# RWKV time mix with an MLP on 8 cores: decay product and G's mix moved ahead of K, both MLP weight scalings moved forward

## The chip, the cores and the metric

One Trainium2 chip with 8 cores on two dies (cores 0 to 3, 4 to 7). Every core runs the same program on its own share of the batch (2 of 16 sequences); no data pass between cores. The metric is the device time in microseconds of the slowest core.

## What is computed

A layer norm of x (16 x 512 tokens x 256 channels, f32), then x + attention + MLP of the normed tokens. The reference, cut:

```python
xx = shifted(x) - x
m = tanh((x + xx*maa_x) @ maa_w1).reshape(.., 5, 32); m = einsum(m, maa_w2)   # five mixes w k v r g
xw, xk, xv, xr, xg = (x + xx*(maa_f + m_f) for f in "wkvrg")
r, k, v = xr @ W_r, xk @ W_k, xv @ W_v
g = silu(xg @ W_g)
w = time_decay + tanh(xw @ decay_w1) @ decay_w2
wdec = exp(-exp(w))                                   # 16 heads of 16 channels
y_t = r_t (S + u k_t v_t^T);  S = S*wdec_t + k_t v_t^T   # scan over tokens
attn = (group_norm(y) * g) @ W_o
w1, w2 = ((q - 128) * scales by groups of 128 rows)   # int32 to f32, 256x1024 and 1024x256
mlp = n + 0.5 * (silu(layer_norm(n) @ w1 + b1) @ w2 + b2)   # n: the normed x
out = n + attn + mlp
```

## The kernel before

A core's 1024 tokens are cut into 4 units of 256 tokens (`UNITS`, numbered 0 to 3; two units to a sequence). Channels lie on the 128 partitions in two halves. For each unit the same chain runs: normalise and transpose (`xn`), the rank-32 mix products (`rank`, `mixes`), the five mixed inputs (`mixed`), the projections V, K, R, G (`project`), the decay in two products (`decay_rank`, then `decay_out`), the scan, the group norm and gate, the output product, and beside it the MLP (`z_turn`, `mlp_in`, `mlp_silu`).

The scan is done without a loop over tokens: `levels` (L1178 ff.) on DVE multiplies r, k and the decay together within blocks of 8 tokens, in three levels, and gives PE the inputs for `scores`; `rises` are the block sums on PE, copied by ACT (`odd_rises`, L926) and added by DVE (`even_rises`, L1275); `grows` (L918, ACT) spreads the block decays; `scan` (L1284, DVE) runs over the 32 blocks; `times_r` (L1294, DVE) writes `z_buf`, which PE sums into y (`sum_y`, L626).

The order is written out by hand: each engine has one list of calls in program order (PE from L698, ACT from L983, DVE from L1353, GpSimd and SP shorter ones), and an engine does nothing out of that order. Engines wait for each other by semaphores. All PE results but y go through 7 PSUM banks (`ring`), taken in turn by the table `tiles()` (L61 ff.): tile n lies in bank n modulo 7, may be filled when tile n - 7 has been copied out, and the position in the table is also the count that waits compare with. So a table that names tiles in another order has to go with PE, ACT and DVE lists in that order.

Places that the change touches:

- PE, unit 0: `project(0, K_, "k")` is the K product (L462); `decay_out(0)` makes the second decay product (`dw`, L532) and, interleaved with it, G's mix product (`mg`, L528) from one tanh (`tdh`, L859).
- ACT, unit 0: `keys` (L886, L888) copies K out twice; `mix(0, G_)` (L854) copies G's mix out; `decays` (L866, L870) takes the two exponentials; `receptances` (L895) copies R.
- DVE, unit 0: `scale_mix` and `add_early` (L1171, L1176) make a mixed input from the copied mix; `levels(0)` starts with L1186 and ends with L1215; `scale_fc1` (L1129) scales the first MLP weights, 128x2048 integers, in the buffer `y1[1]`. ACT then rounds them (L1005, `fc_hi`) and DVE takes the rest (L1135, `fc_lo`). The integers and scales come by two DMAs that SP issues as its last loads at the start (L363, L364).
- DVE, the loop `for s in range(1, UNITS - 1)`: in its first turn (s = 1) `scale_fc2` (L1140) scales the second MLP weights (`fc_sb`), behind `group_norm` (L1333) and `gate` (L1341) of unit 0. PE's `output(0, 0)` needs them: 16 products with these weights (L655, `output_mlp`), then 4 with W_o (L661, `output_mix`), which need the gated y.

```python
def output_mlp(q, t):
    ...
    if q == 0 and t == 0:
        pe.wait_ge(tail_ready, 1)
        pe.wait_ge(fc2_ready, 1)
...
def mix_products(out, q, t):
    pe.wait_ge(yg_ready, q + 1 + (t if q == UNITS - 1 else 0))
```

Of the kernel before, what the change touches and what calls it, by code (L numbers as in the profile page):

```python
# [52 lines left out]
MIXES = ["mv", "mw", "mk", "mr"]  # L53
# [7 lines left out]
def tiles():  # L61

    def of(u, *names):
        return [(name, u) for name in names]

    last = UNITS - 1
    order = of(0, "xn", "w1", *MIXES, "v", "td") + of(1, "xn") + of(0, "k", "mg", "dw", "r")
    order += of(1, "w1") + of(0, "g") + of(1, *MIXES) + of(2, "xn") + of(0, *SCORES, "kt", "vt", "z")
    order += of(1, "v", "td") + of(0, *RISES) + of(1, "k", "mg", "dw", "r")
    order += of(0, FCS[0]) + of(1, "g") + of(0, *FCS[1:3]) + of(2, "w1") + of(0, FCS[3]) + of(1, "z", *SCORES)  # L70
    for s in range(1, last):
        n, q = s + 1, s - 1
        order += of(s, "kt", "vt") + of(n, *MIXES) + of(s, FCS[0]) + of(q, "var") + of(s, FCS[1], *RISES, FCS[2])
        if n < last:
            order += of(n + 1, "xn")
        order += of(s, FCS[3]) + of(n, "v", "td", "k") + of(q, "rstd") + of(n, "mg", "dw", "r", "g")
        order += of(q, *OUTS) + of(n, "z")
        if n < last:
            order += of(n + 1, "w1")
        order += of(n, *SCORES)  # L80
    s, q = last, last - 1
    order += of(s, "kt", "vt", FCS[0]) + of(q, "var") + of(s, *RISES, *FCS[1:]) + of(q, "rstd")
    return order + of(q, *OUTS) + of(s, "var", "rstd")
# [23 lines left out]
def time_mix_and_mlp(nc, x, vectors, time_maa_w1, time_maa_w2, decay_w1, decay_w2, w_proj, w_o,  # L107
                     fc1_q, fc1_s, fc2_q, fc2_s, fc2_b, out):
    ctx = ExitStack()
    with ctx:  # L110
# [345 lines left out]
        def _(pe):  # L456
# [25 lines left out]
            def xn_turn(n):  # L482
                pe.wait_ge(norm_ready, n + 1)
                transpose_in("xn", n, xn_tok)
# [35 lines left out]
            def decay_out(n):  # L520

                drained(pe, "td", n)
                if n == 0:
                    pe.wait_ge(g_padded, 1)
                bank_free(pe, AT["dw", n])
                bank_free(pe, AT["mg", n])
                for a in range(CT):
                    gate_mix = nc.tensor.matmul(bank("mg", n)[:, half(a)], w2g_sb[TD:, half_w(a)], tdh[TD:],  # L528
                                                start=True, stop=True)
                    if a == CT - 1:  # L530
                        gate_mix.then_inc(tile_filled, 1)
                    last = nc.tensor.matmul(bank("dw", n)[:, half(a)], dw2_sb[:, half_w(a)], tdh[0:TD],  # L532
                                            start=True, stop=True)
                last.then_inc(tile_filled, 1)

            def project(n, f, name):

                mixed_up(pe, n, f)
                if n == 0:
                    pe.wait_ge(proj_loaded[WEIGHT_OF[f]], 16)  # L540
                    if f == V_:
                        pe.wait_ge(wv_centred, 1)
                w = wp_sb[WEIGHT_OF[f]]
                fill(name, n, [p for a in range(CT) for p in sum_of(half(a), [
                    (w[:, c, half_w(a)], mixed[f][:, c]) for c in range(CT)])])
# [160 lines left out]
            project(0, V_, "v")  # L706
            decay_rank(0)
            xn_turn(1)
            project(0, K_, "k")
            decay_out(0)  # L710
            project(0, R_, "r")
            rank(1)
            project(0, G_, "g")
# [83 lines left out]
        def _(act):  # L797
# [63 lines left out]
            def decays(n):  # L861

                filled("dw", n)
                need(act, levelled, n * LEVELS)
                for a in range(CT):
                    last = activation(d_sb[:, a * TU:(a + 1) * TU], pair("dw", n)[:, a], ACT.Exp,  # L866
                                      bias=vec[:, TDEC + a:TDEC + a + 1])
                last.then_inc(act_drained, 1)
                drained(act, "dw", n)
                activation(d_sb[:], d_sb[:], ACT.Exp, scale=-1.0).then_inc(decay_ready, 1)  # L870
# [8 lines left out]
            def keys(n):  # L879

                filled("k", n)
                if n > 0:
                    act.wait_ge(tile_filled, after("sc0", n - 1))
                if n >= 2:
                    act.wait_ge(tile_filled, after("kt", n - 2))
                activation(rk[n % 2][:, 1], pair("k", n), ACT.Copy)  # L886
                for a in range(CT):
                    last = activation(e0[:, a], pair("k", n)[:, a], ACT.Copy, scale=vec[:, FAAAA + a:FAAAA + a + 1])  # L888
                last.then_inc(act_drained, 1)

            def receptances(n):
                filled("r", n)
                if n >= 2:
                    act.wait_ge(z_done, (n - 1) * GROUPS)
                activation(rk[n % 2][:, 0], pair("r", n), ACT.Copy).then_inc(act_drained, 1)  # L895
# [18 lines left out]
            def grows(u):  # L914

                act.wait_ge(levelled, (u + 1) * LEVELS)
                need(act, scan_done, u)
                activation(grow[:, :, 1:].rearrange("p (v a) i -> p v a i", a=CT),  # L918
                           d8[:, :, :].unsqueeze(1).to_broadcast([P, K, CT, BLOCKS]), ACT.Copy).then_inc(grow_ready, 1)

            def odd_rises(u):

                act.wait_ge(start_free, u + 1)
                for r in range(STRIPES):
                    filled(RISES[r], u)
                    activation(risen(r), bank(RISES[r], u)[:, TU:].rearrange("p (l t i) -> p l t i", t=TT, i=HERE),  # L926
                               ACT.Copy, scale=parity[:, 1:2]).then_inc(odd_in, 1)
# [64 lines left out]
            values(0)  # L992
            decay_rank(0)
            xn(1)
            keys(0)
            mix(0, G_)
            decays(0)
            receptances(0)
            rank(1)
            normalise(2)  # L1000
# [7 lines left out]
            keys_by_token(0)  # L1008
            values_by_token(0)
            z(0)  # L1010
            grows(0)

            values(1)
            decay_rank(1)
            odd_rises(0)
            keys(1)
            mix(1, G_)
            decays(1)
# [63 lines left out]
        def _(dve):  # L1082
# [44 lines left out]
            def scale_fc1():  # L1127
                dve.wait_ge(fc1_loaded, 32)
                nc.vector.scalar_tensor_tensor(fc1, fc1.bitcast(I32), -128.0, sc1, ALU.add, ALU.mult).then_inc(fc1_scaled, 1)  # L1129
# [43 lines left out]
            def add_early(n, f):  # L1173
                dve.wait_ge(mix_scaled, n * COUNT + order(f))
                m = mixed[f][:, :, :]
                tt(m, m, xnT[:, :, tok(n, 1)], ALU.add).then_inc(g_mixed if f == G_ else mix_ready, 1)  # L1176
# [82 lines left out]
            def carry_over(u):  # L1259

                if u > 0:
                    dve.wait_ge(z_done, u * GROUPS)
                if first_half(u):
                    nc.vector.memset(start[:, :, 0:1], 0.0).then_inc(start_free, 1)
                else:
                    nc.vector.tensor_copy(start[:, :, 0], start[:, :, BLOCKS]).then_inc(start_free, 1)
# [61 lines left out]
            def group_norm(q):  # L1328
                dve.wait_ge(tile_filled, after("rstd", q))
                rstd = bank("rstd", q)[:, 0:TU]  # L1330
                for a in range(CT):
                    y = y_sb[q % 2][:, a]
                    last = nc.vector.scalar_tensor_tensor(y, y, vec[:, GNG + a:GNG + a + 1], rstd, ALU.mult, ALU.mult)  # L1333
                last.then_inc(dve_drained, 1)
# [48 lines left out]
            scale_mix(0, G_)  # L1383
            add_early(0, G_)
            carry_over(0)
            levels(0)
            scale_fc1()
            scale_mix(1, V_)
            add_early(1, V_)
            scale_mix(1, W_)  # L1390
# [21 lines left out]
            for s in range(1, UNITS - 1):  # L1412
                n, q = s + 1, s - 1
                inside_first(s)
                if s == 1:
                    y_out(q)
                inside_last(s)
                for f in MIX_ORDER[:-1]:
                    scale_mix(n, f)
                inverse(q)  # L1420
                even_rises(s)
                scan(s)
                for g in range(GROUPS):
                    times_r(s, g)
                scale_mix(n, G_)
                add_early(n, G_)
                group_norm(q)
                gate(q)
                carry_over(s + 1)
                if s == 1:  # L1430
                    scale_fc2()
                if n + 1 < UNITS:
                    shift(n + 1)
                    mix_rank(n + 1)
                levels(n)
                y_out(s)
                residual(q)
                add_out(q)
                split_z(n)
# [70 lines left out]
```

## Time and profile before

| | us |
|---|---|
| median of 3 runs | 196.11 (195.37 to 196.39) |
| the profiled execution | 195.79 |
| its span, core 0, the slowest | 194.0 |
| spans of the other cores | 190.0 to 192.1 |
| PE busy, core 0 | 170.8 (88%) |
| DVE busy | 156.1 (80%) |
| ACT busy | 113.9 (59%) |
| GpSimd busy | 27.1 (14%) |

The span goes from a core's first to its last instruction; the time is 1.79 us longer than the longest span. Times in the views are microseconds from the span's start. PE's busy time counts pipelined matmuls and says little of how far it is from its peak. What matters below is which engine stands still, at which instruction, and who ended that wait. The share of the whole span is an average over stages: DVE runs nearly without a hole from 26 to 67 us, PE from 100 us on.

### The profile page before, as it was taken

To read this page: it belongs to the slowest core of one execution; us is meant where nothing else is said; L and a number is where in the kernel's file an instruction comes from. 1 tells how busy PE (TensorE), PEld (TensorE's weight loads), DVE (VectorE), ACT (ScalarE), POOL (GpSimd) and SP (SyncE) were. 2 spreads that over 40 slices of the span, in tenths; PEclk is the share of its full clock that TensorE was granted. 3 is DMA by queue.
4 is the path that set the end of the run, shared out by engine and by line. 5 is a ranking of instruction groups with operands and counts; after the bars stand their busy time and mean duration, and the time that the engine had idled before them with its cause. 6 is when DMAs were issued, how large, how long until landed. Compare 5 with 4: busy or idle time off the path is not lost. (4 is left out here: it accounts for less than half of the span.)

```text
span 194.0 us, 4026 instructions; the slowest of 8 cores (190.0 to 194.0 us)
## 1 busy us (share of the span) xinstructions
PE 170.8 (88%) x1602; PEld 128.0 (66%) x1602; DVE 156.1 (80%) x264; ACT 113.9 (59%) x229; POOL 27.1 (14%) x63
## 2 busy tenths in 40 slices
PE   7656999399699299997969999997999999999994
PEld 6435685367686067975547769865587699675972
DVE  4379879999999998699999549799997299994512
ACT  3326598799955619887860149986861379910100
POOL 2559640000000000810000000900000000000000
PEclk9975998889999958999997999999999999999999
DMA  4899980000000000590000010680000100000101
GB/s 114 226 275 322 310 234 0 2 3 0 3 0 0 0 3 0 81 140 3 0 0 2 0 59 0 94 129 0 0 0 0 57 0 3 0 3 0 58 1 54
DMA packets 8435, 10.57 MB, mean 54 GB/s; under 512 B 896, under 2 KB 7904, under 8 KB 8160
## 3 DMA queue, kind: packets, MB, share of 16 engines
q1 hardware_dynamic: 6240, 8.21, 14.6%
q0 software_dynamic: 2176, 2.10, 7.6%
q8 instruction: 13, 0.21, 0.4%
q14 instruction: 6, 0.05, 0.1%
HBM read 7.16 MB, written 1.05 MB: 42 GB/s over the span
## 5 line engine op out<-in xcount | busy, mean ns | idle before, releaser
L1294 DVE TENSOR_TENSOR z_buf<-start,rk 128x2048 f32<-128x2048 f32 x16 | 35.8, 2286 | 0.1
L655 PE MATMUL ring<-fc_sb,y 128*128 128x256 f32 x128 | 31.2, 399 | 1.9 <-DVE fc_sb L1140 1.9
L655 PEld LDWEIGHTS ring<-fc_sb,y 128*128 128x128 f32 x128 | 24.9, 199 | 7.4 <-issue 3.9
L626 PE MATMUL y_ps<-z_buf,gather 128*32 128x256 f32 x256 | 18.7, 413 | 4.9 <-DVE z_buf L1294 4.9
L434 POOL DMA_DIRECT2D mixed<-xnT x8 | 10.0, 1983 | 89.4 <-DVE mixed L1171 89.4
L462 PE MATMUL ring<-hT_hi,fc_hi 128*128 128x256 f32 x64 | 19.4, 303 | 0.0
L462 PE MATMUL ring<-hT_lo,fc_hi 128*128 128x256 f32 x64 | 18.0, 282 | 0.0
L462 PE MATMUL ring<-hT_hi,fc_lo 128*128 128x256 f32 x64 | 18.0, 281 | 0.0
L854 ACT ACTIVATE mixed<-ring,vec 128x256 f32<-128x256 f32 x40 | 15.6, 499 | 1.7 <-PE ring L502 1.7
L626 PEld LDWEIGHTS y_ps<-z_buf,gather 128*32 128x32 f32 x256 | 7.0, 115 | 14.0 <-DVE z_buf L1294 7.2
L969 ACT ACTIVATE y<-ring,vec 128x256 f32<-128x256 f32 x32 | 13.3, 499 | 4.4 <-PE ring L462 4.4
L1171 DVE TENSOR_TENSOR mixed<-mixed,xx 128x512 f32<-128x512 f32 x20 | 13.5, 687 | 2.8 <-ACT mixed L854 2.7
L462 PEld LDWEIGHTS ring<-hT_hi,fc_hi 128*128 128x128 f32 x64 | 12.1, 189 | 2.2 <-issue 1.7
L462 PEld LDWEIGHTS ring<-hT_lo,fc_hi 128*128 128x128 f32 x64 | 12.1, 189 | 0.1
L462 PEld LDWEIGHTS ring<-hT_hi,fc_lo 128*128 128x128 f32 x64 | 12.0, 188 | 0.0
L462 PE MATMUL ring<-mixed,wv_sb 128*128 128x256 f32 x32 | 9.8, 459 | 2.4 <-DVE mixed L1176 2.4
L557 PE MATMUL ring<-e,head_ones 128*64 128x256 f32 (+2 forms) x64 | 9.7, 431 | 1.5 <-DVE e L1208 1.5
L1275 DVE SCALAR_TENSOR_TENSOR start<-ring,parity,start 128x128 f32<-128x128 f32 x32 | 8.6, 342 | 2.8 <-ACT start L926 2.7
L910 ACT ACTIVATE vx<-ring,here 128x512 f32<-128x512 f32 x16 | 9.7, 690 | 1.7 <-PE ring L581 1.7
L462 PEld LDWEIGHTS ring<-mixed,wv_sb 128*128 128x128 f32 x32 | 7.1, 232 | 4.2 <-DVE mixed L1176 3.1
L1284 DVE TENSOR_TENSOR_SCAN start<-grow,start 128x1056 f32<-128x1056 f32 x4 | 9.4, 2358 | 0.4
L462 PE MATMUL ring<-mixed,wg_sb 128*128 128x256 f32 x32 | 7.9, 390 | 1.5 <-DVE mixed L1176 1.5
(149 smaller groups left out, 357.1 us busy)
## 6 DMA issues: line engine op xcount, KB each, us to landing
mixed<-xnT POOLq DMA_DIRECT2D x8, 256.0 KB, 6.1
y<-fc_q SPq DMA_DIRECT2D x1, 1024.0 KB, 11.3
y<-fc_s SPq DMA_DIRECT2D x1, 1024.0 KB, 13.2
fc_sb<-fc_q SPq DMA_DIRECT2D x1, 1024.0 KB, 14.0
sc<-fc_s SPq DMA_DIRECT2D x1, 1024.0 KB, 12.8
out<-resid SPq DMA_DIRECT2D x3, 256.0 KB, 2.5
x_sb<-x SPq DMA_DIRECT2D x2, 256.0 KB, 3.6
x_sb<-x SPq DMA_DIRECT2D x1, 512.0 KB, 8.8
```

Source lines behind the costliest of these rows:

```text
L434: nc.gpsimd.dma_start(mixed[f][:, :, :], xnT[:, :, tok(n, 1)], accum_op=ALU.add).then_inc(mix_added[f], 16)
L462: last = nc.tensor.matmul(ring[0:rows, AT[name, u] % RING, part], w, m, start=start, stop=stop)
L557: last = nc.tensor.matmul(ring[rows, AT[name, n] % RING, at:at + width], head_ones[:], e[:, a], start=True, stop=True)
L626: last = nc.tensor.matmul(y_ps[rows, g // 2], gather[:, k], z[:, i * 2 + lo, a], start=(k == 0), stop=(k == STRIPES - 1))
L655: nc.tensor.matmul(out, y1[q % 2][:, f, t * P:(t + 1) * P], fc2_sb[:, f], start=(f == 0), stop=False)
L854: last = activation(mixed[f][:, a], pair(TILE_OF[f], n)[:, a], ACT.Identity, bias=vec[:, k:k + 1])
L910: last = activation(vx[:, i].rearrange("p t c -> p (t c)"), bank("vt", u), ACT.Copy, scale=here[:, i:i + 1])
L969: last = activation(y1[u % 2][:, f + k], pair(f"fc{f}", u)[:, k], ACT.Silu, bias=vec[:, FC1B + f + k:FC1B + f + k + 1])
L1171: tt(m, m, xx[n % 2][:, :, :], ALU.mult).then_inc(mix_scaled, 1)
L1275: last = nc.vector.scalar_tensor_tensor(s, own[:, :, t], parity[:, 0:1], s, ALU.mult, ALU.add)
L1284: nc.vector.tensor_tensor_scan(s, grow[:, :, :].rearrange("p l i -> p (l i)"), s, 0.0, ALU.mult, ALU.add).then_inc(scan_done, 1)
L1294: tt(z_of(u, g)[:, :, :, :], start[:, g * lanes:(g + 1) * lanes, 0:BLOCKS].unsqueeze(3).to_broadcast([P, lanes, BLOCKS, STEP]), rk[u % 2][ ...
```

## The change

Five moves, nothing added or taken away. On PE `decay_out(0)` goes ahead of K's product of unit 0, and the table of tiles follows. On ACT the copy of G's mix and the decay's exponentials of unit 0 go ahead of K's copies, and `grows(0)` goes behind `odd_rises(0)`. On DVE `scale_fc1` goes ahead of `levels(0)`, and `scale_fc2` ahead of unit 0's group norm and gate.

```diff
--- before.py
+++ after.py
@@ -64,7 +64,7 @@
         return [(name, u) for name in names]
 
     last = UNITS - 1
-    order = of(0, "xn", "w1", *MIXES, "v", "td") + of(1, "xn") + of(0, "k", "mg", "dw", "r")
+    order = of(0, "xn", "w1", *MIXES, "v", "td") + of(1, "xn") + of(0, "mg", "dw", "k", "r")
     order += of(1, "w1") + of(0, "g") + of(1, *MIXES) + of(2, "xn") + of(0, *SCORES, "kt", "vt", "z")
     order += of(1, "v", "td") + of(0, *RISES) + of(1, "k", "mg", "dw", "r")
     order += of(0, FCS[0]) + of(1, "g") + of(0, *FCS[1:3]) + of(2, "w1") + of(0, FCS[3]) + of(1, "z", *SCORES)
@@ -706,8 +706,8 @@
             project(0, V_, "v")
             decay_rank(0)
             xn_turn(1)
+            decay_out(0)
             project(0, K_, "k")
-            decay_out(0)
             project(0, R_, "r")
             rank(1)
             project(0, G_, "g")
@@ -992,9 +992,9 @@
             values(0)
             decay_rank(0)
             xn(1)
-            keys(0)
             mix(0, G_)
             decays(0)
+            keys(0)
             receptances(0)
             rank(1)
             normalise(2)
@@ -1008,11 +1008,10 @@
             keys_by_token(0)
             values_by_token(0)
             z(0)
-            grows(0)
-
             values(1)
             decay_rank(1)
             odd_rises(0)
+            grows(0)
             keys(1)
             mix(1, G_)
             decays(1)
@@ -1383,8 +1382,8 @@
             scale_mix(0, G_)
             add_early(0, G_)
             carry_over(0)
+            scale_fc1()
             levels(0)
-            scale_fc1()
             scale_mix(1, V_)
             add_early(1, V_)
             scale_mix(1, W_)
@@ -1424,11 +1423,11 @@
                     times_r(s, g)
                 scale_mix(n, G_)
                 add_early(n, G_)
+                if s == 1:
+                    scale_fc2()
                 group_norm(q)
                 gate(q)
                 carry_over(s + 1)
-                if s == 1:
-                    scale_fc2()
                 if n + 1 < UNITS:
                     shift(n + 1)
                     mix_rank(n + 1)
```

On PE, unit 0, between the transposes of unit 1's tokens (L478) and R's product (`wr_sb`); `tdh` is the tanh, `w2g_sb` and `dw_sb` are the weights of G's mix and of the decay, `wk_sb` K's:

```order
 L478 MATMUL ring<-ident,xn_tok 128x128 x4
+L528 MATMUL ring<-tdh,w2g_sb 128x256
+L532 MATMUL ring<-tdh,dw_sb 128x256
+L528 MATMUL ring<-tdh,w2g_sb 128x256
+L532 MATMUL ring<-tdh,dw_sb 128x256
 L462 MATMUL ring<-mixed,wk_sb 128x256 x4
-L528 MATMUL ring<-tdh,w2g_sb 128x256
-L532 MATMUL ring<-tdh,dw_sb 128x256
-L528 MATMUL ring<-tdh,w2g_sb 128x256
-L532 MATMUL ring<-tdh,dw_sb 128x256
 L462 MATMUL ring<-mixed,wr_sb 128x256 x4
```

The four decay rows moved past K's row; the rows around them stayed. (One f32 row of this list shows as two matmuls in the trace.)

On ACT, unit 0, behind the tanh (L859) and the copy of unit 1's transposed tokens (L830); L886 and L888 are K's copies, L854 G's mix, L866 and L870 the exponentials, L895 R's copy:

```order
 L859 ACTIVATE tdh<-ring 128x256
 L830 ACTIVATE xnT<-ring 128x2x256
-L886 ACTIVATE rk<-ring 128x512
-L888 ACTIVATE e<-ring,vec 128x256 x2
 L854 ACTIVATE mixed<-ring,vec 128x256 x2
 L866 ACTIVATE d_sb<-ring,vec 128x256 x2
 L870 ACTIVATE d_sb<-d_sb 128x512
+L886 ACTIVATE rk<-ring 128x512
+L888 ACTIVATE e<-ring,vec 128x256 x2
 L895 ACTIVATE rk<-ring 128x512
```

K's two rows moved behind the exponentials.

On DVE, loop turn s = 1, from unit 2's mix of G (L1171, L1176) to the shift of unit 3 (L1118); L1333 is the group norm, L1341 the gate, L1140 `scale_fc2`. Before:

```order
102 L1176 TENSOR_TENSOR mixed<-mixed,xnT 128x512
103 L1333 SCALAR_TENSOR_TENSOR y_sb<-y_sb,vec,ring 128x256 x2
104 L1341 SCALAR_TENSOR_TENSOR y_sb<-y_sb,vec,g_sb 128x256 x2
105 L1264 MEMSET start 128x32
106 L1140 SCALAR_TENSOR_TENSOR fc_sb<-fc_sb,sc 128x2048
107 L1118 TENSOR_TENSOR xx<-xnT 128x512
```

And now (the changed file is one line shorter, so its line numbers there are one less):

```order
102 L1175 TENSOR_TENSOR mixed<-mixed,xnT 128x512
103 L1139 SCALAR_TENSOR_TENSOR fc_sb<-fc_sb,sc 128x2048
104 L1332 SCALAR_TENSOR_TENSOR y_sb<-y_sb,vec,ring 128x256 x2
105 L1340 SCALAR_TENSOR_TENSOR y_sb<-y_sb,vec,g_sb 128x256 x2
106 L1263 MEMSET start 128x32
107 L1117 TENSOR_TENSOR xx<-xnT 128x512
```

The scaling moved past the group norm and the gate. `scale_fc1` moves in the same way from row 42, behind the ten rows of `levels(0)`, to row 32, ahead of them.

## Rows read from the trace of the kernel before

**Rows 1.** Spans: core, us from first to last instruction, mean granted clock of TensorE
```profile
core 0: 194.0 us, clock 0.940
...
core 4: 192.1 us, clock 0.957
```

**Rows 2.** Busy time of each engine in two stretches, core 0
```profile
26.00:67.00 41.00, 33.96 (x344) 24.00 (x342) 39.66 (x60) 33.53 (x66) 0.84 (x4) 0.93 0.06 14
...
100.00:116.00 16.00, 15.37 (x83) 11.47 (x84) 10.59 (x20) 4.14 (x9) 0.00 (x0) 0.89 0.06 18
```

**Rows 3.** Timeline of DVE, core 0: start, us, instruction, [idle before, releaser]
```profile
22.62 0.88 DVE L1164 SCALAR_TENSOR_TENSOR xxx<-xx,vec,xnT 128x256 f32<-128x256 f32 x2
25.09 0.70 DVE L1171 TENSOR_TENSOR mixed<-mixed,xx 128x512 f32<-128x512 f32 x1 [1.58 <-ACT mixed L854]
...
26.96 0.69 DVE L1186 TENSOR_TENSOR e<-e,rk 128x512 f32<-128x512 f32 x1 [0.39 <-ACT rk L895]
...
32.71 2.28 DVE L1129 SCALAR_TENSOR_TENSOR y<-y,y 128x2048 f32<-128x2048 int32 x1
34.92 0.69 DVE L1171 TENSOR_TENSOR mixed<-mixed,xx 128x512 f32<-128x512 f32 x1
...
46.03 2.15 DVE L1275 SCALAR_TENSOR_TENSOR start<-ring,parity,start 128x128 f32<-128x128 f32 x8
```

**Rows 4.** Timeline of ACT, core 0
```profile
20.69 0.39 ACT L859 ACTIVATE tdh<-ring 128x256 f32<-128x256 f32 x1 [0.43 <-PE ring L516]
...
24.20 0.85 ACT L854 ACTIVATE mixed<-ring,vec 128x256 f32<-128x256 f32 x2
...
27.13 1.08 ACT L809 ACTIVATE xn_tok<-x_sb,ln 128x256 f32<-128x256 f32 x2
...
35.03 1.91 ACT L1005 ACTIVATE fc_hi<-y 128x2048 fp32r<-128x2048 f32 x1 [1.99 <-DVE y L1129]
...
42.86 1.11 ACT L918 ACTIVATE grow<-d 128x1024 f32<-128x1024 f32 x1
...
44.55 1.72 ACT L926 ACTIVATE start<-ring,parity 128x256 f32<-128x256 f32 x4
```

**Rows 5.** Timeline of PE, core 0: K, the first decay product, R
```profile
21.07 1.89 PE L462 MATMUL ring<-mixed,wk_sb 128*128 128x256 f32 x8
22.89 0.48 PE L528 MATMUL ring<-tdh,w2g_sb 64*128 64x256 f32 x1
...
23.95 1.99 PE L462 MATMUL ring<-mixed,wr_sb 128*128 128x256 f32 x8
```

**Rows 6.** Core 6: issue of the first weights' scales, and us from issue to landing
```profile
8.55 0.99 SPq L364 DMA_DIRECT2D y<-fc_s  x1
...
y<-fc_s SPq DMA_DIRECT2D x1, 1024.0 KB, 15.0
```

**Rows 7.** Timeline of PE, core 0: the third sum of y of unit 0
```profile
67.92 1.94 PE L626 MATMUL y_ps<-z_buf,gather 128*32 128x256 f32 x16 [1.96 <-DVE z_buf L1294]
```

**Rows 8.** Timeline of DVE, core 0, loop turn s = 1
```profile
96.38 0.86 DVE L1333 SCALAR_TENSOR_TENSOR y_sb<-y_sb,vec,ring 128x256 f32<-128x256 f32 x2
...
98.11 2.26 DVE L1140 SCALAR_TENSOR_TENSOR fc_sb<-fc_sb,sc 128x2048 f32<-128x2048 int32 x1
...
114.82 0.69 DVE L1125 TENSOR_TENSOR hT_lo<-hT,hT_hi 128x512 fp32r<-128x512 f32 x1 [1.98 <-ACT hT_hi L840]
```

**Rows 9.** Core 0: PE's timeline; granted clock by 40 slices of 4.85 us, in tenths
```profile
96.71 1.99 PE L462 MATMUL ring<-mixed,wg_sb 128*128 128x256 f32 x8
100.63 5.38 PE L655 MATMUL ring<-fc_sb,y 128*128 128x256 f32 x16 [1.92 <-DVE fc_sb L1140]
...
PEclk9975998889999958999997999999999999999999
```

**Rows 10.** Timeline of PE, core 4: the same products
```profile
100.14 3.69 PE L655 MATMUL ring<-fc_sb,y 128*128 128x256 f32 x16 [1.47 <-DVE fc_sb L1140]
```

**Rows 11.** Timeline of GpSimd, core 0: the power of unit 2's and 3's variances
```profile
22.73 1.25 POOL L422 TENSOR_TENSOR ln<-ln,minus_half 128x4 f32<-128x4 f32 x1
```

## Prediction

> **What bounds the kernel now.** I read the core spans first: core 0 ends last, at 194.0 us, core 4 at 192.1 [rows 1]. The profiled execution took 195.79 us, 1.79 us more than that span; the median of the runs, 196.11 us, is 0.32 us above it. Then the stretches: between 26 and 67 us DVE is busy for 39.66 of 41 us, so there DVE sets the pace; between 100 and 116 us it is PE, 15.37 of 16 us [rows 2]. So a change of order can help in two ways: by filling DVE's idle time ahead of 67 us, or PE's around 100 us. The timelines show both holes. On DVE: 1.58 us at 25.09, waiting for ACT's copy of G's mix, and 0.39 us at 26.96, waiting for r; then comes `levels(0)` up to 32.71 and only behind it `scale_fc1`, 2.21 us from start to next start (32.71 to 34.92) [rows 3]. ACT has meanwhile finished unit 1's mixes and waits 1.99 us for that scaling before it rounds the weights at 35.03 [rows 4].
>
> **Part 1: decay's second product and G's mix ahead of K.** Nothing is added; the same instructions change places. PE can take the eight decay products when ACT's tanh is done, at 20.69 + 0.39 = 21.08; K starts today at 21.07, so PE loses at most 0.1 us. The products took 23.95 - 22.89 = 1.06 us, so they end near 22.2 and K's follow; R's end where they do now, as the same work lies ahead of them [rows 4, 5]. ACT's copy of G's mix (0.85 us, at 24.20 today, behind K's copies) runs from 22.2 to 23.05. DVE is free at 22.62 + 0.88 = 23.50 and no longer waits: 1.58 us won. K's copies now come behind the decay's two exponentials, and they must be there, with r, when `levels(0)` starts; r was the later of the two and does not move.
>
> **Part 2: first MLP weights scaled ahead of the levels.** DVE's work from 25.09 up to the 0.39 us wait lasts 26.96 - 0.39 - 25.09 = 1.48 us, so it now ends at 23.50 + 1.48 = 24.98. There `scale_fc1` starts, if its data are in SBUF. Its later load is issued at 8.55 on core 6 and takes 15.0 us, so it lands at 23.55, the latest of the eight cores [rows 6]. The scaling fills 24.98 to 27.19, and hides the 0.39 us. `levels(0)` starts 0.23 us later than now, takes 26.96 to 32.71 as before, and ends at 32.94. Unit 1's mixes, now at 34.92, start there: **1.97 us earlier**, which is 1.58 + 0.39, as DVE's work is the same. ACT rounds the weights at 33.04 with no wait, so the z tokens, PE's transposes and V of unit 1 come about 2 us earlier too.
>
> What is late next: `even_rises(0)` on DVE (46.03 now, 44.06 then) needs ACT's odd rises (44.55, 1.72 us for four). These move with ACT by 1.99 us or more, since `grows(0)`, ahead of them at 42.86 with 1.11 us, goes behind them. That costs nothing: the odd rises end by 44.55 + 1.72 - 1.99 = 44.3 and the copy by 45.4, and the scan that needs it comes behind the even rises, at 46.03 + 2.15 - 1.97 = 46.2 [rows 3, 4]. On the way to 67 us, PE is released by DVE (1.96 us for `z_buf` at 67.92) [rows 7], so PE, and everything behind it, moves with DVE. I take 1.97 us for parts 1 and 2; the bounds are 0 (some other wait takes the whole) and 1.97 plus 0.2 for better PE overlap.
>
> **Part 3: second MLP weights ahead of the group norm.** Now group norm and gate run from 96.38, `scale_fc2` from 98.11 to 100.37 [rows 8]. PE ends G's products at 96.71 + 1.99 = 98.70 and stands for 1.92 us until the weights are there [rows 9]. Swapped, the scaling runs from 96.38 to 98.6 and PE goes on at 98.7: **1.92 us won** on core 0, 1.47 on core 4 [rows 9, 10]. Behind the scaling wait group norm and gate (98.11 - 96.38 = 1.73 us), which end near 100.35 instead of 98.1. PE needs them only for the mix product, after 16 products of the MLP that take 3.69 us on core 4: 102.4, so 2 us of slack. DVE's work behind them starts at the same 100.3. PE is the bound in this stretch, and DVE's next two stalls are on it: at 114.82 it still waits for ACT's copy of the transposed z [rows 8]. So the gain goes through.
>
> **The clock behind the stall.** On core 0 those 16 products took 5.38 us, on core 4 3.69 us; the granted clock on core 0 is 0.7 in the slice from 101.9 to 106.7, part of it at 1.2 and part at 2.4 GHz, and 0.9 or more in every slice behind it [rows 9, 10]. This fall comes right behind PE's 1.92 us of standing. Core 4, which stood for 1.47, did not have it. With the wait gone I count it as won: 5.38 - 3.69 = 1.69 us, on core 0 alone. The Trainium skill (TensorE: Matmul & The Clock Gate, Part 1: The HAM clock gate) says that the gate's window runs freely, so that where the clock changes differs from run to run. By that rule the 1.69 us may only land at another wait or on another core, and the time would be that of the first rival.
>
> **Sum.** Core 0: 194.0 - 1.97 - 1.92 - 1.69 = 188.4. Core 4: 192.1 - 1.97 - 1.47 = 188.7, now the slowest. That is 5.3 us less span; 188.7 + 1.79 = 190.5 against the profiled execution's 195.79, and 0.3 more, as the median lies above it: **190.8 us**.
>
> **Rivals.**
> 1. *The clock falls elsewhere.* There are other waits of PE left (1.96 us at 67.92) [rows 7], and one slow core of eight is enough. Such a core would again lose what core 0 lost, 1.7 us: 192.5. For it: the slice from 67.9 to 72.8 on core 0, behind that wait, has 0.5. Against it: from 77.6 on, the one slice under 0.9 is that behind the wait that goes [rows 9].
> 2. *GpSimd is held by a busier DVE.* Its L422 took 1.25 us from 22.73, beside DVE's work up to 23.50, and ended at 23.98 [rows 11]; it feeds ACT's normalisation of unit 2's tokens at 27.13 [rows 4]. DVE now works on from 23.50 to 27.19 without a hole. If L422 is held until 27.19, ACT starts at some 27.8, 0.7 us later, and with it the odd rises that DVE needs near 44: 191.5. For it: L422's length. Against it: DVE still pauses at each semaphore between its instructions. The Trainium skill (SBUF — State Buffer, SBUF: two separate sides) calls the pair of SBUF ports that both engines use an exclusive lock, held for a whole instruction of DVE with two SBUF inputs; the 1.25 us agrees with that.
> 3. *Parts 1 and 2 are lost to another wait*, for example K's copies arriving late at `levels(0)`, or odd rises with PE at 1.2 GHz. DVE then waits where it now works: 190.8 + 1.97 = 192.7. The margins above (0.3 to 2 us) speak against the whole being lost.
> 4. *Part 3 is lost*: the mix product waits as long for the gate as PE did for the weights. Then 196.11 - 1.97 = 194.1. The 2 us of slack speak against it.
> 5. *The other side: slower.* `scale_fc1` now stands in DVE's queue ahead of `levels(0)` and so ahead of unit 0's scores. If its data land later than 24.98, every us is DVE's, and DVE is the bound. From a landing at 30.3 the whole gain is gone; at 32.0 the time would be 190.8 + 7.0 = 197.8. The load shares the DMA engines with the second weights. Against it: 23.55 was the latest landing.
> 6. *Nothing changes*, 196.1: the order is fixed by program text here, so only a bound that I do not see could do that.
>
> **Chances.** Forecast 0.60 (its own range 189.6 to 191.6); clock 0.18; GpSimd 0.08; parts 1 and 2 lost 0.07; part 3 lost 0.03; no change 0.02; slower 0.02. A difference of 0.5%, 1.0 us, is about what a measurement of this kernel can tell from none. All cases but the last two are faster by more: faster 0.96, same 0.02, slower 0.02. The range reaches down to 189.6, 1.2 us under the forecast (the 0.2 us of overlap, and a chip whose slowest core is 1 us nearer to the others), and up to 193.2, past the clock case and the loss of parts 1 and 2 with 0.5 us for what each is off.
>
> **What would show it.** Right: DVE without idle time from 23.5 to 72 us; `scale_fc1` near 25; ACT's rounding near 33 with no wait; DVE's mixes of unit 1 near 33; PE's 16 products right behind G's, in about 3.7 us on every core; the mix product not waiting for the gate; from there to the end the same length as now. Wrong: DVE waiting for a DMA ahead of `scale_fc1`; `levels(0)` waiting for K; DVE waiting at the odd rises near 44 us; a PE wait of 1.5 us or more at the mix product; a core whose clock falls in a stretch where PE is the bound.

## The result and the profile after

The changed kernel took **190.59 us** (median of 4 executions, 190.25 to 190.92); the kernel before, 196.01 (4 executions). The ratio is 0.973, 95% interval 0.969 to 0.976: 5.4 us faster, where 190.8 was forecast. In part of the executions of most kernels, pairs of cores ran at a granted clock near 0.81 (from 30 to 40 us on, where a trace shows it); these cores are left out of the mean spans below, and such executions, with a few in which one die as a whole ran longer at a lower clock, out of the times and ratios, which leaves two runs with none.

The profiled execution took 190.92 us. Its core spans, against [rows 1]:

```profile
core 0: 187.3 us, clock 0.961
...
core 4: 187.7 us, clock 0.973
core 5: 188.0 us, clock 0.973
...
core 7: 189.1 us, clock 0.964
```

DVE's timeline on core 0, against [rows 3]:

```profile
22.61 0.88 DVE L1163 SCALAR_TENSOR_TENSOR xxx<-xx,vec,xnT 128x256 f32<-128x256 f32 x2
23.40 0.68 DVE L1170 TENSOR_TENSOR mixed<-mixed,xx 128x512 f32<-128x512 f32 x1
24.12 0.69 DVE L1175 TENSOR_TENSOR mixed<-mixed,xnT 128x512 f32<-128x512 f32 x1
24.77 2.25 DVE L1128 SCALAR_TENSOR_TENSOR y<-y,y 128x2048 f32<-128x2048 int32 x1
26.95 0.68 DVE L1185 TENSOR_TENSOR e<-e,rk 128x512 f32<-128x512 f32 x1
...
32.68 0.69 DVE L1170 TENSOR_TENSOR mixed<-mixed,xx 128x512 f32<-128x512 f32 x1
...
43.79 2.15 DVE L1274 SCALAR_TENSOR_TENSOR start<-ring,parity,start 128x128 f32<-128x128 f32 x8
46.03 2.36 DVE L1283 TENSOR_TENSOR_SCAN start<-grow,start 128x1056 f32<-128x1056 f32 x1
...
78.15 2.16 DVE L1274 SCALAR_TENSOR_TENSOR start<-ring,parity,start 128x128 f32<-128x128 f32 x8 [1.08 <-ACT start L926]
...
92.94 2.28 DVE L1139 SCALAR_TENSOR_TENSOR fc_sb<-fc_sb,sc 128x2048 f32<-128x2048 int32 x1
95.14 0.86 DVE L1332 SCALAR_TENSOR_TENSOR y_sb<-y_sb,vec,ring 128x256 f32<-128x256 f32 x2
```

Both holes of [rows 3] are closed: no bracket, so no idle time before an instruction, stands from 23.40 to 46.03. The levels start where they did (26.95, before 26.96), with the first scaling already behind them. ACT's timeline, against [rows 4], shows G's mix at 22.30, straight behind the decay's products, and the rounding without its wait of 1.99 us:

```profile
22.30 0.84 ACT L854 ACTIVATE mixed<-ring,vec 128x256 f32<-128x256 f32 x2 [0.46 <-PE ring L532]
...
32.84 1.97 ACT L1005 ACTIVATE fc_hi<-y 128x2048 fp32r<-128x2048 f32 x1
```

PE's output products on core 0, against [rows 9]; the same two numbers, 0.21 and 3.69, stand on all eight cores:

```profile
95.48 3.69 PE L655 MATMUL ring<-fc_sb,y 128*128 128x256 f32 x16 [0.21 <-DVE fc_sb L1139]
```

The time of a core splits into five stages at these starts, read from the same timelines: unit 1's mix input (L1164, now L1163), the scan of unit 0 (L1284, L1283), the second unit's even rises (L1275, L1274), PE's output products (L655), and last the start of DVE's last instruction:

| stage | before, core 0 | before, core 4 | after, core 0 | after, core 5 | after, core 7 |
|---|---|---|---|---|---|
| to the mix input | 22.62 | 23.31 | 22.61 | 22.27 | 24.50 |
| to the scan | 25.65 | 25.63 | 23.42 | 23.43 | 23.44 |
| to the even rises | 33.32 | 32.17 | 32.12 | 33.19 | 32.16 |
| to the output products | 19.04 | 19.03 | 17.33 | 17.33 | 17.33 |
| to the end | 90.75 | 89.06 | 89.06 | 89.06 | 89.08 |

So parts 1 and 2 gave 2.2 us and part 3 gave 1.7 on each of these cores. What differs between cores is the start and two places where the clock may fall: about 1.1 us in the third stage, and 1.69 in the last, which no core of the change shows.

How large the first hole was, the 1.58 us, depended on PE's clock further back. PE waits 2.36 us ahead of V of unit 0, and in the kernel before V then took 2.42 to 3.78 us on seven cores, but 1.99 on core 6; from 16 to 18 us the granted clock was 0.50 on core 0 and 1.00 on core 6. V on core 0 and on core 6, then DVE's first step on G's mix on core 6:

```profile
16.01 3.62 PE L462 MATMUL ring<-mixed,wv_sb 128*128 128x256 f32 x8 [2.36 <-DVE mixed L1176]
```

```profile
16.51 1.99 PE L462 MATMUL ring<-mixed,wv_sb 128*128 128x256 f32 x8 [2.36 <-DVE mixed L1176]
```

```profile
23.95 0.69 DVE L1171 TENSOR_TENSOR mixed<-mixed,xx 128x512 f32<-128x512 f32 x1 [0.16 <-ACT mixed L854]
```

On core 6 K's product starts 3.4 us after V's start, on core 0 5.1, and DVE waits 0.16 us for G's mix where the other seven wait 1.55 to 1.58. Its stage to the scan took 24.25 us, theirs 25.62 to 25.65 (26.21 on core 2, which also waited 0.51 us for the odd rises); in the change it is 23.42 to 23.44 on all eight, with V at 1.99 us as at 3.78. So parts 1 and 2 gave 2.2 us or more where the clock had fallen at V, and 0.8 where it had not.

### The profile page after: what moved, and what is told of

Same layout as the page of the kernel before. It is cut to its first block and busy times, and to the rows that moved or that the text cites. A ratio compares the mean times of both kernels' runs of the same rounds, so it can differ in the third digit from the quotient of the medians.

```text
span 189.1 us, 4026 instructions; the slowest of 8 cores (186.8 to 189.1 us)
## 1 busy us (share of the span) xinstructions
PE 167.5 (89%) x1602; PEld 125.9 (67%) x1602; DVE 155.7 (82%) x264; ACT 114.2 (60%) x229; POOL 28.4 (15%) x63
## 5 line engine op out<-in xcount | busy, mean ns | idle before, releaser
L655 PE MATMUL ring<-fc_sb,y 128*128 128x256 f32 x128 | 29.5, 383 | 0.2 <-DVE fc_sb L1139 0.2
L655 PEld LDWEIGHTS ring<-fc_sb,y 128*128 128x128 f32 x128 | 23.8, 190 | 5.2 <-issue 2.2
L626 PE MATMUL y_ps<-z_buf,gather 128*32 128x256 f32 x256 | 18.0, 401 | 4.9 <-DVE z_buf L1293 4.8
L854 ACT ACTIVATE mixed<-ring,vec 128x256 f32<-128x256 f32 x40 | 15.7, 508 | 2.5 <-PE ring L502 2.0
L1274 DVE SCALAR_TENSOR_TENSOR start<-ring,parity,start 128x128 f32<-128x128 f32 x32 | 8.6, 343 | 2.4 <-ACT start L926 2.3
L1283 DVE TENSOR_TENSOR_SCAN start<-grow,start 128x1056 f32<-128x1056 f32 x4 | 9.4, 2358 | 0.4
```

The source lines that it names most:

```text
L626: last = nc.tensor.matmul(y_ps[rows, g // 2], gather[:, k], z[:, i * 2 + lo, a], start=(k == 0), stop=(k == STRIPES - 1))
L655: nc.tensor.matmul(out, y1[q % 2][:, f, t * P:(t + 1) * P], fc2_sb[:, f], start=(f == 0), stop=False)
L854: last = activation(mixed[f][:, a], pair(TILE_OF[f], n)[:, a], ACT.Identity, bias=vec[:, k:k + 1])
L1274: last = nc.vector.scalar_tensor_tensor(s, own[:, :, t], parity[:, 0:1], s, ALU.mult, ALU.add)
L1283: nc.vector.tensor_tensor_scan(s, grow[:, :, :].rearrange("p l i -> p (l i)"), s, 0.0, ALU.mult, ALU.add).then_inc(scan_done, 1)
```

## The experiments

Each kernel is the one before or the change with the edit shown. The mean spans are over cores of all executions, their number in brackets; "before" is the kernel before on the same chip.

| kernel | us | ratio, 95% interval | mean span (cores) | before | difference |
|---|---|---|---|---|---|
| the change again | 189.7 to 191.06 | 0.970 (0.967 to 0.973) | 187.76 (44) | 192.83 | -5.07 |
| parts 1 and 2 | none | none | 189.57 (8) | 192.56 | -2.99 |
| parts 1 and 2 again | 194.5, 195.86 | 0.997 (0.987 to 1.006) | 190.43 (62) | 192.79 | -2.36 |
| part 3 alone | 192.75 to 193.43 | 0.985 (0.982 to 0.989) | 189.88 (32) | 192.56 | -2.68 |
| part 2 alone | 194.01 to 194.76 | 0.992 (0.990 to 0.995) | 190.70 (48) | 192.56 | -1.86 |
| part 1 alone | none | none | 192.44 (36) | 192.56 | -0.12 |
| grows back | 189.69 to 191.07 | 0.971 (0.968 to 0.974) | 187.76 (54) | 192.83 | -5.07 |
| late scales | 197.56, 198.09 | 1.008 (1.004 to 1.011) | 194.11 (32) | 192.83 | +1.28 |
| V filled | 189.9 to 190.92 | 0.969 (0.966 to 0.972) | 187.47 (52) | 192.83 | -5.36 |
| parts 1, 2, wait filled | 193.25 | none | 190.10 (30) | 192.79 | -2.69 |
| sum's wait filled | 189.9 to 191.07 | 0.975 (0.967 to 0.982) | 187.70 (44) | 192.79 | -5.09 |
| both filled | 189.41 to 189.81 | 0.969 (0.958 to 0.980) | 187.18 (40) | 192.79 | -5.61 |

**The change again**, unedited.

> The change itself, as the base for the three kernels that are run beside it: 190.6.

It repeated.

**Part 3 alone** (the edit stands in the kernel before; the run of parts 1 and 2 is its reverse in the change):

```diff
+                if s == 1:
+                    scale_fc2()
                 group_norm(q)
                 gate(q)
                 carry_over(s + 1)
-                if s == 1:
-                    scale_fc2()
```

> The kernel before with part 3 alone. Theory: PE's 1.92 us wait for the second weights falls to about 0.2 and the 16 products behind it take 3.7 us on every core; before, core 0 lost 1.7 more there: 196.0 - 1.7 = 194.3 if the slowest core had no fall of the clock there, 192.6 if it had. Group norm and gate end 2.2 us later and nobody waits for them. Rival (PE waits for the gate instead): a wait of 1.5 us or more ahead of the mix product, 196.

It gave 2.8 us on the slowest core. All eight cores read 17.33 us to the output products, 0.21 us of wait and 3.69 us, so 1.71 us on each core are the part itself. The rest I put down to the clock behind PE's wait, which fell on no core here; the mean granted clock of the cores counted rose from 0.962 to 0.970, which does not say where.

**Parts 1 and 2 without part 3**, run twice.

> The change without part 3: the second weights are scaled behind the gate, as before. Theory (DVE's early hole and PE's wait at 100 us are two separate gains): the gain up to the scan of unit 0 stays, 2.2 us, and the wait of 1.9 us for the second weights comes back on every core: 190.6 + 1.7 = 192.3 where no core's clock falls behind that wait, up to 194.0 where the slowest core's clock falls there (1.7 us more). Rival (the early gain is taken by a later wait and all of the change is part 3): 196.

> Parts 1 and 2 without part 3, a second time, beside the run with idle products. Theory: DVE reaches the scan of unit 0 23.4 us after the levels' first step (25.65 before), the wait for the second scaled weights is 1.92 us, and the time is 192 to 193.5 us, 2.2 us and some of the clock under the kernel before. Rival (parts 1 and 2 are lost behind another wait): 194.5 us or more. The first output product group takes 5.38 us on one or more cores.

The stage to the scan took 23.43 us on all sixteen cores, so the two parts work by themselves. Yet the second run's time fell short of what the theory expected and lay where its rival had it: 194.5 and 195.86. The trace says why, and it is not another wait of DVE. PE's 1.92 us wait for the second weights was still there, and behind it the clock fell on five cores of eight. Core 5, the slowest (192.7 us): its output products, then 2 us windows (the third last number is the granted clock):

```profile
99.32 5.38 PE L655 MATMUL ring<-fc_sb,y 128*128 128x256 f32 x16 [1.92 <-DVE fc_sb L1139]
```

```profile
98.00:100.00 2.00, 0.68 (x3) 0.66 (x4) 1.96 (x3) 2.00 (x5) 0.00 (x0) 1.00 0.00 0
100.00:102.00 2.00, 2.00 (x6) 1.61 (x6) 1.90 (x5) 0.00 (x0) 0.00 (x0) 0.51 0.01 4
102.00:104.00 2.00, 2.00 (x7) 1.59 (x7) 1.90 (x5) 0.00 (x0) 0.00 (x0) 0.63 0.00 0
```

PE is busy for 0.68 us of the first window, and the next two run at 0.51 and 0.63, near the 1.2 GHz level. Core 5 had also lost 1.3 us in the third stage (33.42). The mean core gained 2.4 us, the slowest of eight much less.

**The same with the wait filled**: six products whose result is overwritten, in that wait.

```diff
                     pe.wait_ge(tail_ready, 1)
+                    for _ in range(6):
+                        nc.tensor.matmul(bank(name, q)[:, 0:C], ident[:], w2_sb[:, :], start=True, stop=True)
                     pe.wait_ge(fc2_ready, 1)
```

> Parts 1 and 2 without part 3, and in TensorE's 1.92 us wait for the second scaled weights six idle products of 128x256, which a later product overwrites. Theory (it is the idle wait itself that makes the granted clock fall behind it): the first output product group takes 3.69 us on all eight cores, while the wait for the scaling stays as long in sum; without the idle products it took 5.38 us on 1 core of 8 in the kernel before and on some cores of each earlier run that had the wait, and on none of the 40 cores whose wait was 0.21. Six products take about 1.4 us at the full clock, so they end before the wait does and cost nothing. Time 0.3 to 1.5 us under the run without them. Rival (the clock falls there whatever TensorE does in the wait): 5.38 us on one to four cores, time the same.

Core 5, PE's timeline and windows:

```profile
95.09 2.75 PE L671 MATMUL ring<-w_sb,ident 128*128 128x256 f32 x12
97.68 3.62 PE L655 MATMUL ring<-fc_sb,y 128*128 128x256 f32 x16
```

```profile
96.00:98.00 2.00, 2.00 (x11) 1.77 (x10) 1.96 (x4) 1.85 (x4) 0.00 (x0) 1.00 0.00 0
98.00:100.00 2.00, 2.00 (x11) 1.77 (x10) 1.90 (x5) 0.00 (x0) 0.00 (x0) 1.00 0.02 4
```

The clock stays at 1.00 and the products take 3.62 us, on all eight cores. So it is PE's standing that lets the clock fall, and not the place. The price was mis-estimated: six products take 2.75 us, not 1.4, and end after the weights are ready, so the stage to the output products is 19.54 in place of 19.04. (An f32 product leaves two records here: six stand as x12, and the x16 of the output products are 8 in the code, 0.46 us each.) One execution, 193.25, is too few for a ratio; the mean core gained 0.3 us more than without filling, too little to tell from none.

Over the traces of the five kernels in which PE waited 1.47 to 1.96 us for the second weights, the output products took 5.38 us on 12 of 34 cores (1 of 8 in the kernel before, 5 of 8 in parts 1 and 2 again), and, over the other traces, on none of 62 where it waited 0.24 us or less, nor on the 8 with the wait filled.

**Part 2 alone** (in the kernel before):

```diff
-            levels(0)
             scale_fc1()
+            levels(0)
```

> The kernel before with part 2 alone: first weights scaled ahead of the levels, K still ahead of the decay product. Theory (DVE's busy time counts, a move pays only where it fills a hole): the 1.58 us wait for G's mix stays, the scaling starts at 26.6 and covers only the 0.39 us wait for r; levels 1.8 us later, mixes of unit 1 some 0.4 us earlier than before: 195.6, within 0.5% of before. Rival (ACT's 1.99 us wait ahead of the rounding is what counted): 194.0.

DVE's timeline on core 0:

```profile
25.35 0.70 DVE L1171 TENSOR_TENSOR mixed<-mixed,xx 128x512 f32<-128x512 f32 x1 [1.58 <-ACT mixed L854]
26.08 0.69 DVE L1176 TENSOR_TENSOR mixed<-mixed,xnT 128x512 f32<-128x512 f32 x1
26.73 2.25 DVE L1129 SCALAR_TENSOR_TENSOR y<-y,y 128x2048 f32<-128x2048 int32 x1
...
28.90 0.68 DVE L1186 TENSOR_TENSOR e<-e,rk 128x512 f32<-128x512 f32 x1
```

G's mix is still waited for, the wait for r is hidden. From the mix input to the scan it is 25.11 us (22.89 to 48.00) against 25.65: 0.54 us, where 0.39 was the hole. (Core 2, whose V took 1.99 us, waited 0.16 us and took 23.70, against the 24.25 of core 6 before: 0.55 again.) The measured 1.4 us is more, and this stage does not show the rest: in the trace one core of eight lost its clock at the output products, as in the kernel before, and none in the third stage. The mean granted clock of the cores counted was 0.973, against 0.962 before, so fewer falls of the clock are the likely rest. Whether the part changes how often that happens, or those executions were lucky, stays open.

**Part 1 alone** (the change with the two scalings where they were before; with it goes `grows(0)` behind `odd_rises(0)`).

> The change with the scaling of both weights at its old place: only the decay product and G's mix ahead of K (and the copy of the block decays behind the odd rises). Theory: DVE makes G's mixed input at 23.4 without waiting, is done at 24.8 and then waits some 1.7 us for r; levels start at about 26.6 instead of 26.96: 0.4 us won, 195.6. So parts 1 and 2 bring some 0.4 us each alone and 2.2 together. Rival (the two gains add: 1.6 from this, the rest from the scaling): 194.4.

DVE's timeline on core 0:

```profile
24.29 0.68 DVE L1170 TENSOR_TENSOR mixed<-mixed,xx 128x512 f32<-128x512 f32 x1
25.01 0.69 DVE L1175 TENSOR_TENSOR mixed<-mixed,xnT 128x512 f32<-128x512 f32 x1
...
27.48 0.69 DVE L1185 TENSOR_TENSOR e<-e,rk 128x512 f32<-128x512 f32 x1 [1.72 <-ACT rk L895]
```

The wait for G's mix is gone and comes back as one for r: 0.39 has become 1.72 us. The stage to the scan is 25.29 us, 0.36 less than before. (Cores 5 and 7, with V at 1.99 us, waited 0.30 us for r and took 24.44 and 24.30, no less than core 6 before.) Alone the parts give 0.36 and 0.54 on core 0; together 2.2. Part 1 takes DVE's first wait away, and part 2 puts 2.2 us of work where the second would open.

**Grows back**: ACT's `grows(0)` ahead of `odd_rises(0)` again, as before the change.

```diff
             z(0)
+            grows(0)
             values(1)
             decay_rank(1)
             odd_rises(0)
-            grows(0)
```

> The change with ACT's copy of the block decays (unit 0) back ahead of V's copy and the odd rises. Theory (it has slack on either side): the odd rises start 0.95 us later, near 42.3, their four copies still lead the even rises on DVE (43.8 on, 0.54 us each): 190.6, no difference. Rival (it was moved because DVE would wait for the odd rises): DVE waits about 0.5 us there, 191.1.

No difference: the odd rises (L926, four instructions) run from 42.73 to 44.52 on core 0, and DVE's even rises (eight) start at 44.21 without a wait.

**Late scales**: SP issues the first weights' scales behind the second ones.

```diff
-                sp.dma_start(sc1, spread(fc1_s.rearrange("a n -> (a n)"))).then_inc(fc1_loaded, 16)
...
                 sp.dma_start(sc2[:], spread(fc2_s.rearrange("a n -> (a n)"))).then_inc(fc2_loaded, 16)
+                sp.dma_start(sc1, spread(fc1_s.rearrange("a n -> (a n)"))).then_inc(fc1_loaded, 16)
```

> The change with the load of the first scales issued behind the load of the second ones, so that it lands late. Theory (rival 5 of the prediction: DVE is the bound, and every us that the data come behind 24.8 is lost): time = 190.6 + landing - 24.8; with a landing at 29 to 31 us, 194.8 to 196.8. Rival (DVE's later waits, 1.1 us at the odd rises near 78 us and 1.8 us at the split near 108, take up part of it): 2 to 3 us less than that.

DVE's timeline on core 6, with the longest wait (the shortest of the eight is 3.84 us):

```profile
32.63 2.29 DVE L1128 SCALAR_TENSOR_TENSOR y<-y,y 128x2048 f32<-128x2048 int32 x1 [8.15 <-DMA y<-fc_s]
```

This is the rival on the other side, brought about. The scales came later than I had expected, and each us counted in full: on the slowest core the scaling starts at 33.32 us, 6.65 after that of the change's slowest core (26.67), and the span is 195.8 in place of 189.1, 6.7 more. In the change itself no core waits for this load.

**V filled**: four idle products in PE's 2.4 us wait ahead of unit 0's V.

```diff
             mixes(0)
+            for _ in range(4):
+                nc.tensor.matmul(y_ps[:, 0], ident[:], w2_sb[:, :], start=True, stop=True)
             project(0, V_, "v")
```

> The change with four extra 128x256 products into a bank that is overwritten later, in PE's wait ahead of V of unit 0, where V's eight products took 3.6 us instead of 2.0. Theory (DVE is the bound from 15 us on, so PE's clock there costs only on a core where DVE waits for the transposes of unit 1: core 7, 1.37 us, which is the slowest): between 189.3 and 190.6. Rival (PE there is not on any path): 190.6; or the extra products come later than the mixed input and cost up to 0.5 us: 191.1.

V on core 7, of the change, then with the idle products:

```profile
16.66 3.78 PE L462 MATMUL ring<-mixed,wv_sb 128*128 128x256 f32 x8 [2.42 <-DVE mixed L1175]
```

```profile
14.38 1.99 PE L707 MATMUL y_ps<-w_sb,ident 128*128 128x256 f32 x8
16.84 1.99 PE L462 MATMUL ring<-mixed,wv_sb 128*128 128x256 f32 x8 [0.46 <-DVE mixed L1177]
```

In the change V took 1.99 us on one core, 2.4 on two and 2.96 to 3.78 on five; here 1.99 on all eight. The stage to the mix input runs from 21.90 to 23.19 us in place of 22.19 to 24.50. In the kernel before, these four products alone might have taken some 1.4 us of the 1.58 us hole, an estimate from the cores compared above (1.58 and 0.16); no run shows it. The mean core gained 0.3 us more than the change again did; the times overlap.

**The sum's wait filled**, and **both filled**: six products in PE's 1.96 us wait at 65.7 us (before, it ended at 67.92 [rows 7]), alone and with those ahead of V.

```diff
             scores(1)
+            for _ in range(6):
+                nc.tensor.matmul(y_ps[:, 1], ident[:], w2_sb[:, :], start=True, stop=True)
             sum_y(0, 2)
```

> The whole change, and six idle products of 128x256 in TensorE's 1.96 us wait ahead of the third sum of unit 0 (at 65.7 us in the profile of the change), where the granted clock falls to 0.5 for 4 us on every core and for 6 on one core in eight. Theory (the idle wait makes the clock fall, and the products behind it are on the way to the second states' start, whose VectorE step waits 1.08 us): the clock stays at 1.0 from 66 to 72 us, that step waits under 0.5 us, the interval from the first scan to it is 31.0 to 31.6 us in place of 32.1 to 33.4, and the time 189.0 to 189.8 us. Rival (the wait at 64 us is one of several, and the clock falls anyway): interval and time as for the change, 190.6.

> The whole change, with the idle products of the run before this one and the four ahead of the first V product. Theory: both parts add, so the first V product runs at the higher clock on more cores and the interval from the first scan to the second states' start is 31.0 to 31.6 us on all eight; time 188.6 to 189.5 us. Rival (each only moves the fall of the clock to a later place): 190.0 to 190.8.

Windows of core 5, of the change and then with this wait filled:

```profile
66.00:68.00 2.00, 2.00 (x17) 0.99 (x9) 2.00 (x2) 0.00 (x0) 0.00 (x0) 0.50 0.04 8
68.00:70.00 2.00, 2.00 (x14) 1.77 (x13) 2.00 (x6) 0.60 (x1) 0.00 (x0) 0.50 0.00 0
```

```profile
66.00:68.00 2.00, 2.00 (x24) 1.09 (x23) 2.00 (x2) 0.00 (x0) 0.00 (x0) 1.00 0.04 8
68.00:70.00 2.00, 1.98 (x25) 1.20 (x24) 2.00 (x6) 1.58 (x3) 0.00 (x0) 1.00 0.00 0
```

DVE on core 5, with the wait filled:

```profile
78.16 2.16 DVE L1276 SCALAR_TENSOR_TENSOR start<-ring,parity,start 128x128 f32<-128x128 f32 x8 [1.08 <-ACT start L928]
```

Half of the theory holds. The clock stays at 1.00, and the third stage took 32.1 us on all 16 cores of the two runs; in the other traces 17 of 88 cores took 32.9 to 33.4. But it is not shorter than 32.1: DVE still waits 1.08 us for ACT, so the slow products were covered on the other cores, and I had put PE on the way where ACT was. Alone this gave no gain in time, as the slowest cores were late from the start (24.53 us to the mix input). With both filled three executions, 189.41 to 189.81, lie below seven of the eight of the change and within 0.11 us of the eighth, and the mean core gained 5.61 us where the change again gained 5.07. That points to some 0.5 us to be had; the interval of the ratio is too wide to call it shown.

## Why the prediction came out

- **Part 1 and part 2**: the mechanism held, place by place: no wait took the place of the two that went. But 1.58 and 0.39 are not what the parts give alone (0.36 and 0.54). The size was off: 2.2 us, not 1.97, on core 0 and five others, as an instruction that waits for nothing starts about 0.1 us before the one ahead of it ends (22.61 + 0.88 = 23.49, the next at 23.40), which adding up the brackets leaves out. The upper bound was 2.17. And the 1.58 was taken for a property of the order of work, while most of it was the clock at V: on core 6 it was 0.16, and the two parts gave 0.8 us there. One core in eight of that trace was such a core, and not one of the two that the sum is made for, so the sum did not feel it.
- **Part 3**: mis-sized as well, 1.71 us and not 1.92. I let PE go on at the moment the scaling would end. The hand-over takes time: before, the scaling ended at 98.11 + 2.26 = 100.37 and PE started at 100.63 [rows 8, 9]; after, the scaling ends at 92.94 + 2.28 = 95.22 and PE starts at 95.48. Both rows were read, their difference was not. On core 4, put at 1.47, it gave 1.70 too. The gate's slack was there: no core waits at the mix product.
- **The clock behind the stall**: 1.69 us on core 0, as forecast, with the cause now shown by filling the wait. "On core 0 alone" was the mistake: that is what one execution showed. Part 3 alone moved the mean core by 2.68 us, 0.97 more than its 1.71. If all of that were this fall, 0.97 / 1.69, some six cores in ten, had been losing it, an estimate; the traces had it on 12 of 34.
- **The sum**: core 0 was put at 188.4 and came to 187.3, because the other fall, 1.2 us in the third stage, was not there either; that was luck, as core 5 had it. The slowest was not core 4 (put at 188.7, it came to 187.7) but core 7, at 189.1, late from its V at the lower clock. So the 190.8 is near for a sum whose errors partly cancel: gains some 1 us larger on both cores forecast, and a late start on another.
- **Rival 1** (the clock falls elsewhere) is what still sets the slowest core of the trace, though the time did not reach its 192.5: the falls that are left cost 0.8 to 1.3 us in the third stage, or lie at V. The Trainium skill (TensorE: Matmul & The Clock Gate, Part 1: The HAM clock gate) lets the place of such a change differ from run to run; the 12 of 34 cores agree, and so do the 17 of 88.
- **Rival 2**: GpSimd was held, but at a later instruction, which cost nothing. Its timeline on core 0:

```profile
22.86 1.10 POOL L422 TENSOR_TENSOR ln<-ln,minus_half 128x4 f32<-128x4 f32 x1
...
24.95 2.13 POOL L425 TENSOR_TENSOR ln<-ln 128x4 f32<-128x4 f32 x1
```

  L425 works on four elements a partition and lasts as long as the scaling beside it (24.77 to 27.02); before, with no scaling there, it took 0.20 us. This agrees with the Trainium skill (SBUF — State Buffer, SBUF: two separate sides), which has the shared ports locked for a whole DVE instruction with two SBUF inputs, against a GpSimd instruction that reads SBUF. What ACT needed for unit 2's tokens was done with L423, ahead of L425, so they start at 27.11, before 27.13 [rows 4]. L422's 1.25 us, on which the rival leant, says little of it: the same power at L427 takes 1.01 us in the kernel before, so most of L422 is its own work.
- **Rival 3** did not occur in the change; without part 2 it does, with 1.72 us at r. **Rival 4** did not occur. **Rival 5** did not occur; brought about, each us of the load's delay cost one. **Rival 6** did not occur: the interval of the ratio lies clear of 1.

## What to carry over

Where an engine stands at two waits in a row, moving the first alone only lengthens the second: look for work that can stand in between, and count both moves as one. With eight cores the slowest decides, so a change that shortens every core can be half lost to one core whose clock falls; count with a wait of PE not its length alone but the clock that it may cost behind it, and read how often such a fall comes from several executions, not from one. Ask what made a wait as long as it is: here most of DVE's 1.58 us went back to the clock behind a wait of PE some 8 us earlier. When a wait is to go, subtract the hand-over that stays.

## What the hardware showed that I had not expected

A wait of PE of 1.5 to 2 us ahead of the same products cost 1.69 us behind it on 12 of 34 cores, and nothing on the other 22. Products whose result nobody reads kept the clock up through such a wait on all 8 cores, and through the 1.96 us wait ahead of the sum on all 16, at 0.46 to 0.50 us each; they are free only as long as they end before the wait does. And a GpSimd instruction on four elements a partition went from 0.20 to 2.13 us beside one long DVE instruction.
